# Two attentions, a hex attention and a grouped convolution on one core: group norm moved to GpSimd, attention values on 64-row tiles, one matmul for the group statistics, the last reciprocals on ScalarE

## The chip, the cores and the metric

The kernel runs on one core of a Trainium2 chip. The metric is the device time in microseconds (us), lower is better. The profile shows the core's engines: TensorE (PE; its weight loads are a row of their own, PEld), VectorE (DVE), ScalarE (ACT), GpSimd (POOL) and SyncE (SP), which here only starts transfers.

## The reference

Input x is 8 images of 16 x 16 tokens with 64 channels, all in float32. Four layers follow each other:

```python
# L0: q = relu(x wq + bq), k = relu(x wk + bk) with 8 channels, v = x wv + bv
out = softmax(q k^T) v + x
# L1: h = group_norm(x, 32 groups of 2 channels); q, k, v = h Wq + bq, ...
out = x + (softmax(q k^T / 8) v) Wo + bo
# L2: attention of 8 heads over 7 hexagonal neighbours, then
x = layernorm(x + attn_out); x = layernorm(x + relu(x w1^T + b1) w2^T + b2)
# L3: 1x1 conv, bn, relu, grouped 3x3 conv (32 groups), bn, relu, 1x1 conv
out = relu(h + x)
```

A group of the group norm is two neighbouring channels over all 256 tokens of one image.

## The kernel before

Two images make a pair: their channels lie on partitions 0 to 63 and 64 to 127, tokens along the columns. There are four pairs (`PAIRS`), so xT, yT (after L0), hT (after the group norm) and zT (after L1) have 128 x 256 elements per pair. Each of the first two attentions is made for 8 images, 16 in all, numbered n = 0 to 15; p = n // 2 counts the pairs through both attentions, 0 to 7. For an image the steps are: `scores(p)` (TensorE, for two images), `maxes(n)` (VectorE, L681), `exps(n)` (ScalarE, L448, with the sums), `normalise(n)` (VectorE, L686 and L690), `transposes(n)` (TensorE, L955), `copy_probT(n)` (ScalarE, L455), `attend(p)` (TensorE, L975) and `residual(p)` (VectorE, L700).

Between the two attentions each pair j goes through the group norm: `stats(j)` makes mean and variance of each channel, `group_stats(j)` averages them over the two channels of a group with matmuls (L1012 with the table pairavg, and L1013, with pairdiff, for half the difference of the two means), `group_variance(j)` puts them together on VectorE (L713, L715), GpSimd takes the power -0.5 (L385), `group_norm(j)` writes hT (VectorE, L720). `project1(j)` and `project1_values(j)` make queries, keys and values of L1 from it. The value projections, `project0_values` (L924) for two pairs at once and `project1_values` (L1039) for one, use a block-diagonal weight of 128 x 128 for the two images of a pair; the two images' halves don't mix.

In L2, `key_products(j)` (L265) are products of queries and neighbour keys, `head_sums(j)` sums them per head on TensorE, and for each two pairs gr VectorE makes `shifted_scores(gr)` (L736, L737), ScalarE `hex_exps(gr)`, and VectorE `weights(gr)`: the total over seven neighbours (L742), its reciprocal (L743) and the product (L744). `cast(j)` spreads the weights over the channels on TensorE (L1103) and `weighted_values(j, h)` multiplies them with the values (L753). `squares`, `variance`, `log_variance`, `inverse_std` and `layer_norm` are the layer norm, `feed_forward1` and `feed_forward2` the feed-forward part. TensorE ends with the nine taps of the grouped convolution (L1219).

There is no scheduler: each engine's order is the list of calls at the end of its function, written by hand, and the semaphores named in the code (`wait_ge`) tie the lists together. An instruction that waits stops all that is behind it on its engine. Transfers are started by SyncE (the four parts of xT, pv with the L0 value weights, p2) and ScalarE (p0, p1).

## Time and profile before

| | |
|---|---|
| time, median of 2 runs | 106.85 us (106.46 and 107.25) |
| profiled execution | 107.1 us, span 105.3 us |
| busy TensorE / VectorE / ScalarE / GpSimd | 93.9 / 68.4 / 54.8 / 26.2 us |
| share of the chain that ended last | PE 55%, DVE 18%, ACT 15%, waiting for nothing the profile shows 5%, DMA 3%, POOL 1% |

Busy time of TensorE includes the tail of each matmul, so it is an upper figure. The time is the span and 1.8 us around it. The chain that ended last is followed back from the last instruction, at each step to what released it.

### The profile page before, as it was taken

Reading aid. Unit: us, or ns where it says so; the run is one execution under the profiler, and the core shown is the slowest. Engines: PE = TensorE matmul, PEld = TensorE weight load, DVE = VectorE, ACT = ScalarE, POOL = GpSimd, SP = SyncE. Lnnn points to the kernel's source line nnn. Section 1 sums busy time; section 2 is a strip of 40 time slices with the busy share of each in tenths; the row PEclk is TensorE's granted clock in tenths of the full one; section 3 lists DMA queues with packets and bytes.
Section 4 is the critical chain, followed back from the end, with each engine's and each line's share of the span. In section 5 each row is a group of like instructions: output and inputs, shape, how many; then the busy total and the mean of one; then the engine's idle time right before and its main releaser. Section 6 shows DMA issues by size and latency. Waiting matters only on the chain.

```text
span 105.3 us, 2327 instructions
## 1 busy us (share of the span) xinstructions
PE 93.9 (89%) x882; PEld 49.1 (47%) x882; DVE 68.4 (65%) x165; ACT 54.8 (52%) x146; POOL 26.2 (25%) x50
## 2 busy tenths in 40 slices
PE   6879999999899989899996868898999998999950
PEld 1326876575757465453652424364223231567420
DVE  2016999888989769999999999944453422201270
ACT  4013979479999999963540100272835373201260
POOL 7996000412011910000000746870000202000000
PEclk9999999999999999999999999999999999999999
DMA  2990000000000000000000000000000000000005
GB/s 71 325 431 18 0 0 0 6 0 3 3 0 0 6 0 0 0 0 6 0 0 0 0 0 6 0 0 0 0 0 0 3 6 3 0 6 6 0 0 199
DMA packets 1595, 2.90 MB, mean 28 GB/s; under 512 B 176, under 2 KB 1200, under 8 KB 1584
## 3 DMA queue, kind: packets, MB, share of 16 engines
q1 hardware_dynamic: 1296, 2.22, 5.7%
q10 hardware_dynamic: 288, 0.54, 1.6%
q8 instruction: 7, 0.11, 0.5%
q14 instruction: 4, 0.03, 0.1%
HBM read 2.23 MB, written 0.52 MB: 26 GB/s over the span
## 4 chain that ended last, share of the span: by engine, by line
PE 55%; DVE 18%; ACT 15%; issue 5%; DMA 3%; POOL 1%; ACTq 0%; DVEq 0%
PE psum L1219 10%; ACT prob L448 6%; PE psum L955 4%; PE psum L944 4%; PE psum L1183 4%; PE psum L1103 4%; PE psum L1198 4%; PE psum L913 3%; PE psum L975 3%; DVE nmax L681 3%; DMA p<-in_p 3%; PE psum L1139 3%; DVE probn L690 2%; DVE qkprod L753 2%; PE psum L1165 2%
## 5 line engine op out<-in xcount | busy, mean ns | idle before, releaser
L448 ACT ACTIVATE prob<-psum,nmax 128x256 f32<-128x256 f32 x32 | 14.8, 479 | 2.2 <-DVE nmax L681 2.0
L1219 PE MATMUL psum<-pads,ctaps 32*32 32x512 f32 x288 | 12.0, 595 | 0.0
L681 DVE TENSOR_REDUCE nmax<-psum 128x2 f32<-128x512 f32 x16 | 10.6, 681 | 2.1 <-PE psum L944 2.1
L455 ACT ACTIVATE probT<-psum 128x512 f32<-128x512 f32 x16 | 9.7, 603 | 1.8 <-PE psum L955 1.4
L955 PE MATMUL psum<-pv,probn 128*128 128x128 f32 x64 | 10.4, 285 | 0.1
L690 DVE TENSOR_SCALAR probn<-prob,rrec 128x256 f32<-128x256 f32 x32 | 9.9, 350 | 0.6
L526 ACT ACTIVATE sq<-psum,prep2t 128x512 f32<-128x512 f32 x4 | 2.7, 687 | 13.4 <-PE psum L1140 10.1
L944 PE MATMUL psum<-k,q 32*128 32x256 f32 (+1 forms) x64 | 8.1, 399 | 1.2 <-DVE k L672 0.7
L1219 PEld LDWEIGHTS psum<-pads,ctaps 32*32 32x32 f32 x288 | 6.6, 103 | 5.1 <-issue 2.2
L955 PEld LDWEIGHTS psum<-pv,probn 128*128 128x128 f32 x64 | 6.9, 144 | 4.3 <-issue 3.7
L975 PE MATMUL psum<-probT,v 128*64 128x256 f32 x64 | 8.7, 392 | 0.1
L385 POOL TENSOR_TENSOR grs<-gvar,minus_half 128x1 f32<-128x1 f32 x4 | 2.5, 622 | 21.0 <-DVE gvar L715 21.0
L791 DVE TENSOR_SCALAR ffh<-psum,bnsh 128x256 f32<-128x256 f32 x4 | 1.8, 480 | 8.4 <-PE psum L1219 8.4
L448 ACT ACTIVATION_READ_ACCUMULATOR prob<-psum,nmax 128x1 f32 x32 | 6.8, 213 | 0.0
L944 PEld LDWEIGHTS psum<-k,q 32*128 32x128 f32 (+1 forms) x64 | 5.2, 185 | 3.4 <-ACT q L441 1.5
L1103 PE MATMUL psum<-att,head_cast 32*128 32x448 f32 x32 | 4.1, 583 | 2.6 <-DVE qkprod L753 1.7
L565 ACT ACTIVATE ffh<-psum,bnsh 128x256 f32<-128x256 f32 x4 | 1.7, 469 | 8.5 <-PE psum L1219 8.5
L426 POOL TENSOR_SCALAR x<-xhat,p,b3f 128x512 f32<-128x512 f32 x2 | 1.5, 765 | 17.4 <-DVE xhat L768 17.4
L975 PEld LDWEIGHTS psum<-probT,v 128*64 128x64 f32 x64 | 3.9, 136 | 3.8 <-ACT probT L455 1.7
L768 DVE SCALAR_TENSOR_TENSOR xhat<-psum,prep2t,rstd 128x512 f32<-128x512 f32 x4 | 3.0, 750 | 3.7 <-ACT rstd L538 3.7
L531 ACT ACTIVATE lnv<-psum,epsln 128x512 f32<-128x512 f32 x4 | 2.7, 687 | 4.1 <-PE psum L1165 2.3
L913 PE MATMUL psum<-xT,p 128*64 128x256 f32 x16 | 4.5, 520 | 0.4 <-DMA p<-in_p 0.4
(169 smaller groups left out, 194.3 us busy)
## 6 DMA issues: line engine op xcount, KB each, us to landing
p<-in_p SPq DMA_DIRECT2D x1, 1012.5 KB, 6.2
xT<-in_xT SPq DMA_DIRECT2D x4, 128.0 KB, 3.7
p<-in_p ACTq DMA_DIRECT2D x1, 448.0 KB, 4.0
out_dram<-xT SPq DMA_DIRECT2D x1, 256.0 KB, 2.1
out_dram<-xT SPq DMA_DIRECT2D x2, 128.0 KB, 2.0
pv<-in_pv SPq DMA_DIRECT2D x1, 128.0 KB, 3.9
p<-in_p ACTq DMA_DIRECT2D x1, 74.5 KB, 2.8
```

The lines of the kernel that those rows point to most:

```text
L448: s.activation(prob[:, n % 3, b, :], S_BANK[n % 4][:, b * TOK:(b + 1) * TOK], ACT.Exp, bias=nmax[:, n, b:b + 1], accum_out=rsum[:, n, b:b ...
L455: s.activation(flat(probT[:, n % 4, :, :]), T_BANK, ACT.Copy).then_inc(probT_sb, 1)
L681: v.tensor_reduce(nmax[:, n, :], S_BANK[n % 4].rearrange("p (b m) -> p b m", b=BLK), AX.X, ALU.max, negate=True).then_inc(max_ready, 1)
L690: v.tensor_scalar(probn[:, n % 2, b, :], prob[:, n % 3, b, :], rrec[:, n, b:b + 1], None, ALU.mult).then_inc(norm_done, 1)
L913: ins = mm(L0_BANKS[n][64 * j:64 * j + 64, 0:TOK], table["wqk0"][:, 64 * n:64 * n + 64], xT[:, 2 * gr + j, :], start=True, stop=True)
L944: ins = mm(S_BANK[2 * (p % 2) + i][:, b * TOK:(b + 1) * TOK], q[own, b * 128:b * 128 + 128], k[own, :], start=True, stop=True)
L955: ins = nc.tensor.transpose(T_BANK[:, mb * TOK + b * 128:mb * TOK + b * 128 + 128], probn[:, n % 2, b, mb * 128:mb * 128 + 128], ident)
L975: ins = mm(OUT_BANK[p][64 * i:64 * i + 64, 0:TOK], val[:, 2 * j + mb, 64 * i:64 * i + 64], probT[:, (2 * p + i) % 4, mb, :], start=mb == 0 ...
L1103: mm(bank[CAST_BANK[(2 * j + q // 2) % 3] + q % 2][:, 0:NB * QTOK], head_cast[quarter_rows(q), 2 * q + jp, :], flat(att[quarter_rows(q), g ...
L1183: ins = mm(FF_BANKS[h][i], w1g[own, 128 * h:128 * h + 128], xhat[own, gr, :], start=True, stop=True)
L1198: ins = mm(D_OUT[gr][64 * i:64 * i + 64, :], w2c[:, h, :], hidden[gr][:, h, i, :], start=False, stop=h == FH - 1)
L1219: ins = mm(CONV2_BANKS[c][32 * q:32 * q + 32, :], ctaps[own, t, :], pads[own, c, :, ty:ty + SIDE, tx:tx + SIDE], start=t == 0, stop=t == T ...
```

## The change

The diff has these parts.

- `project0_values` and `project1_values` make eight (four) matmuls on 64 rows in place of four (two) on 128: the two images of a pair lie on the two halves of the array's rows and write to two PSUM banks. The copies to SBUF read both banks. The values of pairs 0 and 1 are made before the first scores.
- The group statistics are one matmul: pairavg against mean and variance, twice, and a subtraction on VectorE of the channel's own numbers and of a constant. It writes four columns.
- hT is written by GpSimd (L387 of the new kernel), behind the power.
- The reciprocals of the L2 totals are made by ScalarE as exp(-ln(total)), in `inverse_totals`.
- pv is fetched by ScalarE's queue; the table pairdiff goes; a second filler matmul of 128 columns stands at the start; one `keep_busy` goes.
- The lists of calls of all engines are changed.

```diff
             for j in range(PAIRS):
                 pool.wait_ge(gvar_ready, j + 1)
                 g.tensor_tensor(grs[:, j:j + 1], gvar[:, j:j + 1], minus_half[:, 0:1], ALU.pow)\
                     .then_inc(grs_ready, 1)
+                pool.wait_ge(grs_ready, j + 1)
+                g.tensor_scalar(hT[:, j, :], yT[:, j, :], gmv[:, j, 2:3], grs[:, j:j + 1],
+                                ALU.subtract, ALU.mult).then_inc(h_ready, 1)
...
+            def inverse_totals(gr):
+                act.wait_ge(hex_total, gr + 1)
+                s.activation(slog[:, gr, :], ssum[:, gr, :], ACT.Ln).then_inc(hex_log, 1)
+                act.wait_ge(hex_log, gr + 1)
+                s.activation(srec[:, gr, :], slog[:, gr, :], ACT.Exp, scale=-1.0).then_inc(hex_inverse, 1)
...
-            def group_norm(j):
-                dve.wait_ge(grs_ready, j + 1)
-                v.tensor_scalar(hT[:, j, :], yT[:, j, :], gmv[:, j, 0:1], grs[:, j:j + 1],
-                                ALU.subtract, ALU.mult).then_inc(h_ready, 1)
...
+            def exp_totals(gr):
+                dve.wait_ge(hex_exp, gr + 1)
+                v.tensor_reduce(ssum[:, gr, :], sexp[:, gr, :, :].rearrange("p k n -> p n k"), AX.X, ALU.add)\
+                    .then_inc(hex_total, 1)
             def weights(gr):
-                dve.wait_ge(hex_exp, gr + 1)
-                done(v.tensor_reduce(ssum[:, :], sexp[:, gr, :, :].rearrange("p k n -> p n k"), AX.X, ALU.add))
-                done(v.reciprocal(srec[:, gr, :], ssum[:, :]))
+                dve.wait_ge(hex_inverse, gr + 1)
...
+            def keep_warm(b):
+                mm(b, zeros[:, 0:128], rep(zeros[:, 0:128], 4), start=True, stop=True)
+                mm(b[:, 0:128], zeros[:, 0:128], zeros[:, 0:128], start=True, stop=True)
...
             def project0_values(gr):
                 pe.wait_ge(tables_in["pv"], 16)
                 if gr:
+                    pe.wait_ge(q0_sb, 2)
                     pe.wait_ge(k0_sb, 2)
-                for j in range(2):
-                    for b in range(BLK):
-                        ins = mm(V0_BANKS[gr][:, (2 * j + b) * 128:(2 * j + b + 1) * 128],
-                                 xT[:, 2 * gr + j, b * 128:b * 128 + 128], table["wv0_bd"],
-                                 start=True, stop=True)
+                for m in range(2 * BLK):
+                    j, b = 2 * gr + m // BLK, m % BLK
+                    for i in range(2):
+                        ins = mm(V0_BANKS[gr][i][:, CH * m:CH * m + CH], xT[HALF[i], j, b * 128:b * 128 + 128],
+                                 table["wv0_bd"][HALF[i], CH * i:CH * i + CH], start=True, stop=True)
                 ins.then_inc(v0_ps, 1)
...
-                mm(O_BANK[:, 0:2], table["pairavg"], mv[:, j, :], start=True, stop=True)
-                mm(O_BANK[:, 2:3], table["pairdiff"], mv[:, j, 0:1], start=True, stop=True)\
+                mm(O_BANK[:, 0:4].rearrange("p (a b) -> p a b", b=2), table["pairavg"], rep(mv[:, j, 0:2], 2),
+                   start=True, stop=True)\
                     .then_inc(gstats_ps, 1)
...
             project0(0)
+            project0_values(0)
             scores(0)
             scores(1)
             project0(1)
-            project0_values(0)
-            prepare()
+            project0_values(1)
             transposes(0)
             scores(2)
             transposes(1)
-            project0_values(1)
+            prepare()
+            attend(0)
             transposes(2)
```

TensorE at the start, before. L913 is project0, L944 scores, L924 project0_values, L983 to L986 prepare and L955 transposes.

```order
L944 MATMUL psum<-k,q 128x256 x3
L913 MATMUL psum<-xT,p 64x256 [waits x_in2,k0_sb,q0_sb]
L913 MATMUL psum<-xT,p 64x256
L913 MATMUL psum<-xT,p 64x256 [waits x_in3]
L913 MATMUL psum<-xT,p 64x256
L924 MATMUL psum<-pv,xT 128x128 [waits pv_in]
L924 MATMUL psum<-pv,xT 128x128 x3
L983 MATMUL psum<-p 128x128 [waits q0_sb,p1_in]
L984 MATMUL psum<-p 128x1
L985 MATMUL psum<-p 128x1
L986 MATMUL psum<-p 128x1
L955 MATMUL psum<-pv,probn 128x128 [waits norm_done]
```

The same place in the new kernel (L917 project0, L949 scores, L930 project0_values, L962 transposes).

```order
L949 MATMUL psum<-k,q 128x256 x3
L917 MATMUL psum<-xT,p 64x256 [waits x_in2,k0_sb,q0_sb]
L917 MATMUL psum<-xT,p 64x256
L917 MATMUL psum<-xT,p 64x256 [waits x_in3]
L917 MATMUL psum<-xT,p 64x256
L930 MATMUL psum<-pv,xT 128x64 [waits k0_sb,q0_sb,pv_in]
L930 MATMUL psum<-pv,xT 128x64 x7
L962 MATMUL psum<-pv,probn 128x128 [waits v0_sb,norm_done]
```

Between project0(1) and the first transposes now stand the values of pairs 2 and 3, which wait for the queries' copy (q0_sb); those of pairs 0 and 1 have gone ahead of the first scores, and prepare goes behind the second transposes.

GpSimd in the middle of the attentions, before.

```order
L385 TENSOR_TENSOR grs<-gvar,minus_half 128x1 [waits gvar_ready]
L389 TENSOR_SCALAR wvo1g<-wvo,p 128x128 [waits prep_act]
L385 TENSOR_TENSOR grs<-gvar,minus_half 128x1 [waits gvar_ready]
L392 TENSOR_SCALAR ob<-wvo,gmv,p 128x1
L385 TENSOR_TENSOR grs<-gvar,minus_half 128x1 [waits gvar_ready] x2
```

And now.

```order
L380 TENSOR_SCALAR wvo1g<-wvo,p 128x128 [waits prep_act]
L384 TENSOR_TENSOR grs<-gvar,minus_half 128x1 [waits gvar_ready]
L387 TENSOR_SCALAR hT<-yT,gmv,grs 128x256 [waits grs_ready]
L384 TENSOR_TENSOR grs<-gvar,minus_half 128x1 [waits gvar_ready]
L387 TENSOR_SCALAR hT<-yT,gmv,grs 128x256 [waits grs_ready]
L390 TENSOR_SCALAR ob<-wvo,gmv,p 128x1
L384 TENSOR_TENSOR grs<-gvar,minus_half 128x1 [waits gvar_ready]
L387 TENSOR_SCALAR hT<-yT,gmv,grs 128x256 [waits grs_ready]
```

Each power is followed by the norm of its pair, and the scaled value weights (wvo1g) come ahead of the first.

VectorE from the last key products on, before.

```order
L265 TENSOR_TENSOR ffh<-q,k 128x768 [waits k2_sb,q2_sb]
L265 TENSOR_TENSOR ffh<-q,k 128x512 x2
L742 TENSOR_REDUCE ssum<-sexp 128x64 [waits hex_exp]
L743 RECIPROCAL srec<-ssum 128x64 [waits dve_step]
L744 TENSOR_TENSOR att<-sexp,srec 128x448 [waits dve_step]
L736 TENSOR_REDUCE smax<-psum 128x64 [waits hexs_ps]
L737 TENSOR_TENSOR sexp<-psum,smax 128x448 [waits dve_step]
```

And now.

```order
L266 TENSOR_TENSOR ffh<-q,k 128x768 [waits k2_sb,q2_sb]
L266 TENSOR_TENSOR ffh<-q,k 128x512 x2
L747 TENSOR_REDUCE ssum<-sexp 128x64 [waits hex_exp]
L741 TENSOR_REDUCE smax<-psum 128x64 [waits hexs_ps]
L742 TENSOR_TENSOR sexp<-psum,smax 128x448 [waits dve_step]
```

The shifted scores of the second group stand directly behind the first total; the first product and the second total follow them, and the second product comes after three blocks of weighted values, where before the whole of weights(1) stood inside the third block.

In the same way scores(4) on TensorE now stands ahead of attend(2) and project1(1), scores(5) behind project1(2), and on ScalarE exps(15) behind queries2(0), keys2(0), copy_probT(13) and values2(0), in front of which it stood. On VectorE normalise(15) stands behind key_products(0).

## Rows read from the trace of the kernel before

**Rows 1.** Busy time by stretch: bounds, length, busy PE, PEld, DVE, ACT, POOL, clock

```profile
32.00:36.00 4.00, 3.88 (x34) 2.79 (x36) 3.77 (x13) 3.86 (x11) 2.23 (x6) 1.00 0.02 4
70.00:80.00 10.00, 9.66 (x60) 3.51 (x52) 4.65 (x9) 4.75 (x8) 0.42 (x2) 1.00 0.00 0
```

**Rows 2.** Timeline of TensorE at the start: start us, length us, instruction, idle before

```profile
3.54 3.42 PE L913 MATMUL psum<-xT,p 128*64 128x256 f32 x8 [0.43 <-DMA p<-in_p]
...
7.71 1.26 PE L944 MATMUL psum<-k,q 32*128 32x256 f32 x16 [0.75 <-DVE k L672]
...
8.90 1.09 PE L913 MATMUL psum<-xT,p 128*64 128x256 f32 x8
...
9.92 1.16 PE L924 MATMUL psum<-pv,xT 128*128 128x128 f32 x8
...
11.29 0.30 PEld L984 LDWEIGHTS psum<-p 128*128 128x128 f32 x2
...
11.51 0.30 PEld L985 LDWEIGHTS psum<-p 128*128 128x128 f32 x2
```

**Rows 3.** Groups of instructions on the page: busy us, mean ns, idle before

```profile
L448 ACT ACTIVATE prob<-psum,nmax 128x256 f32<-128x256 f32 x32 | 14.8, 479 | 2.2 <-DVE nmax L681 2.0
...
L455 ACT ACTIVATE probT<-psum 128x512 f32<-128x512 f32 x16 | 9.7, 603 | 1.8 <-PE psum L955 1.4
...
L690 DVE TENSOR_SCALAR probn<-prob,rrec 128x256 f32<-128x256 f32 x32 | 9.9, 350 | 0.6
```

**Rows 4.** Timeline of VectorE at the start; the last is normalise(2)

```profile
8.85 1.89 DVE L681 TENSOR_REDUCE nmax<-psum 128x2 f32<-128x512 f32 x3 [1.28 <-PE psum L944]
...
13.08 0.68 DVE L677 COPY v<-psum 128x512 f32<-128x512 f32 x1
...
13.69 0.15 DVE L686 RECIPROCAL rrec<-rsum 128x2 f32<-128x2 f32 x1
```

**Rows 5.** Timeline of the first group norm, and the power of the last

```profile
19.65 0.68 POOL L385 TENSOR_TENSOR grs<-gvar,minus_half 128x1 f32<-128x1 f32 x1 [9.96 <-DVE gvar L715]
...
20.21 0.71 POOL L389 TENSOR_SCALAR wvo1g<-wvo,p 128x128 f32<-128x128 f32 x1
20.36 0.41 DVE L720 TENSOR_SCALAR hT<-yT,gmv,grs 128x256 f32<-128x256 f32 x1
...
33.77 0.55 POOL L385 TENSOR_TENSOR grs<-gvar,minus_half 128x1 f32<-128x1 f32 x1 [4.36 <-DVE gvar L715]
```

**Rows 6.** Timeline of GpSimd: elementwise work with one and with two operations

```profile
6.24 0.94 POOL L372 TENSOR_SCALAR wqk1g<-p 128x256 f32<-128x256 f32 x1
...
83.59 0.76 POOL L426 TENSOR_SCALAR x<-xhat,p,b3f 128x512 f32<-128x512 f32 x1 [13.17 <-DVE xhat L768]
```

**Rows 7.** Timeline: scores(4), and the first key products

```profile
24.95 1.13 PE L944 MATMUL psum<-k,q 64*128 64x256 f32 x8
...
43.42 1.56 DVE L265 TENSOR_TENSOR qkprod<-q,k 128x768 f32<-128x768 f32 x2
```

**Rows 8.** Timeline from the last key products to the first layer norm

```profile
52.20 2.18 DVE L265 TENSOR_TENSOR ffh<-q,k 128x768 f32<-128x768 f32 x3 [0.17 <-ACT k L490]
...
54.30 0.91 DVE L742 TENSOR_REDUCE ssum<-sexp 128x64 f32<-128x448 f32 x1
...
55.25 0.55 DVE L743 RECIPROCAL srec<-ssum 128x64 f32<-128x64 f32 x1
55.84 0.62 DVE L744 TENSOR_TENSOR att<-sexp,srec 128x448 f32<-128x448 f32 x1
...
57.68 3.32 DVE L753 TENSOR_TENSOR qkprod<-psum,v 128x384 f32<-128x384 f32 x8
...
63.53 0.34 PEld L1103 LDWEIGHTS psum<-att,head_cast 32*128 32x128 f32 x8 [1.82 <-DVE att L744]
...
71.08 0.75 DVE L768 SCALAR_TENSOR_TENSOR xhat<-psum,prep2t,rstd 128x512 f32<-128x512 f32 x1 [1.54 <-ACT rstd L538]
```

More of the change, by code:

```diff
@@ L569, in _ @@
             exps(0)
+            exps(1)
             queries0(1)
-            exps(1)
+            copy_probT(0)
             exps(2)
-            copy_probT(0)
+            copy_probT(1)
             exps(3)
             prepared_act()
-            copy_probT(1)
+            exps(4)
             copy_probT(2)
-            exps(4)
             copy_probT(3)
@@ L581, in _ @@
             copy_probT(4)
+            exps(6)
             queries1(0)
+            keys1(0)
             copy_probT(5)
-            keys1(0)
-            values1(0)
-            exps(6)
             exps(7)
-            keys1(1)
-            queries1(1)
             copy_probT(6)
             exps(8)
+            values1(0)
+            copy_probT(7)
+            queries1(1)
+            keys1(1)
+            exps(9)
             values1(1)
-            copy_probT(7)
-            exps(9)
-            exps(10)
-            queries1(2)
             copy_probT(8)
             keys1(2)
+            queries1(2)
+            exps(10)
             values1(2)
@@ L615, in _ @@
             values2(0)
+            exps(15)
             values2(1)
@@ L800, in _ @@
             keys0(0)
+            values0(0)
             maxes(0)
             maxes(1)
+            keys0(1)
+            normalise(0)
+            normalise(1)
             maxes(2)
-            normalise(0)
-            keys0(1)
+            values0(1)
             maxes(3)
-            normalise(1)
-            values0(0)
             normalise(2)
+            maxes(4)
             normalise(3)
-            maxes(4)
-            maxes(5)
-            values0(1)
             residual(0)
@@ L816, in _ @@
             normalise(4)
+            maxes(5)
             group_variance(0)
+            maxes(6)
             normalise(5)
-            group_norm(0)
             residual(1)
             stats(1)
-            maxes(6)
+            normalise(6)
+            maxes(7)
             group_variance(1)
-            maxes(7)
-            group_norm(1)
-            residual(2)
-            normalise(6)
-            stats(2)
             maxes(8)
             normalise(7)
+            residual(2)
+            stats(2)
+            normalise(8)
+            group_variance(2)
             maxes(9)
-            group_variance(2)
-            normalise(8)
-            group_norm(2)
-            maxes(10)
             residual(3)
@@ L838, in _ @@
             normalise(9)
-            normalise(10)
+            maxes(10)
             group_variance(3)
             maxes(11)
-            group_norm(3)
+            normalise(10)
             maxes(12)
             normalise(11)
-            normalise(12)
             residual(4)
             maxes(13)
+            normalise(12)
             maxes(14)
@@ L1038, in project1_values @@
                 for b in range(BLK):
-                    ins = mm(W_BANK[0][:, b * 128:b * 128 + 128],
-                             hT[:, j, b * 128:b * 128 + 128], wvo1g[:, :], start=True, stop=True)
+                    for i in range(2):
+                        ins = mm(W_BANK[i][:, CH * b:CH * b + CH], hT[HALF[i], j, b * 128:b * 128 + 128],
+                                 wvo1g[HALF[i], CH * i:CH * i + CH], start=True, stop=True)
                 ins.then_inc(qkv1_ps, 1)
@@ L1254, in _ @@
             transposes(1)
-            project0_values(1)
+            prepare()
+            attend(0)
             transposes(2)
-            attend(0)
+            scores(3)
             transposes(3)
-            scores(3)
             group_stats(0)
@@ L1265, in _ @@
             group_stats(1)
-            project1_values(0)
-            attend(2)
-            project1(1)
             scores(4)
             transposes(6)
+            attend(2)
+            project1_values(0)
+            transposes(7)
+            project1(1)
             group_stats(2)
+            attend(3)
             project1_values(1)
-            transposes(7)
+            transposes(8)
+            project1(2)
             scores(5)
-            attend(3)
-            project1(2)
-            transposes(8)
+            group_stats(3)
             project1_values(2)
-            group_stats(3)
             transposes(9)
             scores(6)
+            project1(3)
             transposes(10)
-            project1(3)
             attend(4)
@@ L1293, in _ @@
             project2_queries_values(1)
+            project2_keys(1)
             attend(6)
[L1295 removed]
             transposes(14)
             project2_queries_values(2)
+            transposes(15)
             project2_keys(2)
[L1299 removed]
+            attend(7)
             head_sums(0)
[L1301 removed]
             head_sums(1)
@@ L1312, in _ @@
             cast(1)
-            keep_busy()
             keep_busy()
@@ L1421, in packed_inputs @@
     part["pairavg"][:, :] = np.kron(np.eye(64), np.full((2, 2), 0.5))
-    part["pairdiff"][:, :] = np.kron(np.eye(64), np.array([[0.5, -0.5], [-0.5, 0.5]]))
     part["mean64"][:, :] = np.kron(np.eye(2), np.full((64, 64), 1.0 / CH))
```

116 lines of the change are left out of this document (57 added, 59 removed).

## The prediction

> **What bounds the kernel now.** I read the busy time by stretch first, then the timeline around each edit, then the groups by line. In the attention part (about 12 to 44 us) three engines are close to full at once: in the stretch shown VectorE has 3.77 us of 4, ScalarE 3.86, TensorE 3.88 [rows 1]. None bounds alone; what counts is in which order the three hand work to each other. The second row shows another regime: from 70 us on TensorE has 9.66 of 10 us, and it keeps that until the end, while VectorE and ScalarE are half idle [rows 1]. So a saving on VectorE is worth something before about 70 us only, and TensorE's work after it is the same in both kernels.
>
> Round costs, which I use as slots. One normalise is a reciprocal of 0.16 us and two halves that start 0.27 apart and last 0.35: 0.80 us [rows 3, 4]. Three maxes take 1.89: 0.63 each [rows 4]. The exps of one image are two of 0.48, which overlap a little: 0.90; a copy of transposed weights is 0.60 [rows 3]. Scores and attend: 0.85 of stream and 0.2 until the result is there (1.13 or 1.08 for eight instructions); transposes 0.45 and 0.2.
>
> **Values on 64-row tiles: zero.** Before, four matmuls of 128 columns are eight instructions in 1.16 us [rows 2]. The new form has eight matmuls of 64 columns, in two halves of the array that can run side by side, so the streamed columns of each half are halved. But the last rows of the same group show matmuls with a single moving column, and they start 0.22 us apart, two instructions each, 0.11 apiece [rows 2]. That is a 128-column weight load, and the 128-column matmul has the same pace (eight in 0.95 plus the end). Each half of the new form still needs eight loads of 128 columns: 8 x 0.11 = 0.9 us. I take no change for both attentions; the bounds are +0.1 (twice the instructions) and -0.43 for each of two and -0.21 for each of four blocks.
>
> **Group statistics by one matmul.** One of two matmuls goes, two load-bound instructions: 0.22 us [rows 2] on TensorE, four times, and 0.22 off each chain to the group norm. It is real and small: the chain's next wait is VectorE's turn.
>
> **The start.** Here I follow the new order by hand. project0(0) ends at 6.96 as before [rows 2]. The values of pairs 0 and 1 now fill TensorE's gap up to the first scores, so these start at 7.7 as before; VectorE copies the values (0.68, [rows 4]) before the scores are ready. The maxes 0 and 1 end at 10.1, keys 10.5, normalise(0) 11.4 and normalise(1), whose exps now come straight behind the first ones on ScalarE, 12.25. But ScalarE then has queries0(1) (done 11.85), behind it copy_probT(0), and behind that exps(2). TensorE has project0_values(1), which waits for queries0(1), ahead of transposes(0): 11.9 + 0.9 = 12.8, transposes done 13.4, copy done 14.0. Only now exps(2) runs, to 14.95, and ScalarE stood idle for 1.5 us. VectorE does maxes(2), values0(1), maxes(3) meanwhile and is idle from 14.2. Normalise(2) starts at 14.95 where it started at 13.69 [rows 4]: 1.26 late, with one copy of values (0.68) already done that before came later. Net **+0.6 us**.
>
> **Group norm on GpSimd.** It takes 0.41 us from VectorE four times [rows 5]: 1.65 us. On GpSimd there is no row of this form and size. The nearest in form, two operations on 512 columns, takes 0.76, so half of that, 0.38, is the floor; the nearest in size, one operation on 256, takes 0.94 [rows 6]; the one on 128 columns directly behind the power takes 0.71 [rows 5]. I take 0.75, the ends 0.38 and 1.1 (0.94 plus the 0.15 by which the power is slower, 0.68 against 0.55, where VectorE is on SBUF data beside it [rows 5]). The chain from the group variance to the normed tile grows from 1.2 us (19.57 to 20.77) to 0.1 + 0.65 + 0.75 = 1.5. The new matmul wait is not new on TensorE, but behind project1(0) stand transposes(5) and group_stats(1), and these wait with it.
>
> **From 15 us to the key products.** Continuing slot by slot: attend(0) at 15.6, residual and stats of pair 0 to 18.4, its variance at 20.25 (maxes(5) now comes ahead of it), the normed tile 21.8, project1(0) done 22.5, keys and queries copied 23.95. scores(4) no longer stands behind project1(1), which waited for the second group norm: it runs at 24.0 where it ran at 24.95 [rows 7], one us earlier. This is the order's one large gain. It is given back: scores(5) comes behind project1(2), whose tile waits for values1(1), and runs at about 31.2; VectorE waits for it from 31.65 to 32.2. Then variance(3) 33.3, normed tile 34.8, project1(3) 35.4, normalise(10) 34.75, scores(7) 38.6 to 39.65, normalise(13) 41.9, normalise(14) 43.15. Before, all sixteen were normalised when the key products began at 43.42 [rows 7]; now they begin 0.27 earlier with one normalise (0.80) to come: **+0.5 us** in all, so the stretch itself returns only 0.1. VectorE's 1.65 us have gone into its waits, for scores(4) and scores(5), and exps(15) is late as well (44.8).
>
> **Key products to weights.** normalise(15) is behind residual(6) and key_products(0); transposes(15), attend(7), the last residual follow at 50.1, and key_products(3) ends at 54.75 where it ended at 54.38 [rows 8]: **+0.4 us**.
>
> **Last reciprocals on ScalarE.** VectorE loses two reciprocals of 0.55 and one completion wait each: the old weights run from 54.30 to 56.47, 2.17, of which the total is 0.91 and the product 0.63 [rows 8]. ScalarE gets two functions on 64 columns, no row of it; its smallest are about 0.2 to 0.3, so 0.6 with the hand-over. For the first group shifted_scores(1) (1.27) hides it, for the second three blocks of weighted values do. If they did not, 0.6 each would show. From the end of key_products(3) to cast(2), before: 54.38 to 63.53, 9.15 [rows 8]. After: total 0.92, wait for head_sums(3) 0.35 (its matmuls start only when the products end; before, weights(0) covered that), shifted scores 1.27, product 0.65, total 0.95 (cast(0) runs beside it), three blocks of weighted values at 1.22 (eight instructions, two blocks and two thirds, take 3.32 [rows 8]) = 3.66, product 0.65, hand-over 0.05: 8.5. The stage is worth **-0.7 us**, less than the 2 x 0.58 that leave VectorE, since the first total no longer hides head_sums(3).
>
> **Behind it.** VectorE stood idle for 1.54 us before the first layer norm [rows 8], which hangs on cast(2), cast(3), squares(0). It shifts with them. The moved feed-forward blocks keep TensorE back to back by my count: feed_forward2(0, 0) at 3.2 us behind the first block needs a relu that is ready at 1.8, feed_forward1(1, 0) at 5.1 a layer norm ready at 4.3. One keep_busy less, norm_weights ahead of squares(0), the smaller table, the values table on ScalarE's DMA queue (needed at 7 us, where 3.9 us to landing from 1.2 gives 5.1): nothing, each beside longer work. Zero.
>
> **Sum.** Front +0.5, to the end of the key products -0.1, so +0.4; the weights stage -0.7; the rest 0: -0.3 us. The profiled execution was 107.1 us with a span of 105.3, so 106.8 with 105.0. The two timed runs have a median of 106.85, which gives 106.5.
>
> **Rivals.** (1) VectorE is the bound after all, and what leaves it comes through: 1.65 + 2 x 0.58 = 2.8 us, so 104.0. For it: 3.77 of 4 us. Against it: ScalarE is as full in the same row and loses nothing.
> (2) The clock. project0(0) is eight instructions in 3.42 us, the same eight take 1.09 at 8.90 [rows 2], so up to 7 us TensorE goes at the lower of its two levels although the clock column prints 1.00; ahead of it stood 0.43 us without a matmul, which the added filler of 128 columns closes. If the upper level came with it, the second half would wait for its input at 5.00 and end at 6.05: 0.9 less, 105.6.
> (3) The tiles do run at half cost: 2 x 0.43 + 4 x 0.21 = 1.7 us of TensorE, of which perhaps a third lies on the path: 106.0. For it: sixteen instructions on 32-row tiles took 1.26 us [rows 2], so loads of different row groups do run together. The Trainium skill's page TensorE: Matmul & The Clock Gate (section Measured speedup vs the span model) gives packed row tiles about three times the throughput for four tiles at 512 columns; by that rule the block would halve; no row here has it at 64 columns.
> (4) Slower: the group norm on GpSimd, at L387 of the new kernel. At 1.1 us instead of 0.75 the first and the fourth tile, on which TensorE waits, come 0.35 later each, and scores(4), scores(7) and everything behind with them; with exps(15), which ScalarE now has behind three other copies, 0.5 late in its turn: -0.3 + 0.7 + 0.5 = +0.9, so 107.8. It decides from about 0.9 us per tile. For it: 0.94 and 0.71 for one operation. The Trainium skill's GPSIMD Engine Reference (section Key points) holds VectorE to be about twice as fast elementwise and says that the two share SBUF interfaces when VectorE reads two SBUF inputs or runs in a two-port mode; the power's 0.68 against 0.55 agrees in sign.
>
> **Chances.** The forecast 0.38, (1) 0.20, (2) 0.14, (3) 0.06, (4) 0.22. A change below 2% (2.1 us) is about what a measurement of this kernel can't tell from none. Only (1) is beyond it on the fast side: 0.20; beyond 109.0 lies only a small part of (4): 0.05; within 0.75. The range goes from just above (1)'s 104.0, whose chance is spread on both sides, to (4): 104.3 to 108.0.
>
> **What would show it.** Eight (or sixteen) instructions of the values in about 1.1 us: the tiles right, in 0.6: wrong. normalise(2) at 14.9 and ScalarE idle before it. The normed tile 0.75 us on GpSimd. scores(4) at 24.0. The key products starting near 43.2 with one normalise behind. cast(2) at 63.1 or 63.2. project0(0) ending well before 6.9 would be the clock. I am wrong if small waits that a count by slots doesn't see add up over sixteen images, in either direction.

## The result: 114.77 us, slower by 7%, outside the range

The changed kernel takes 114.77 us (median of 11 runs, 113.36 to 117.14); the kernel before took 106.98 in ten runs on the same chip. The ratio is 1.0702, with a 95% interval of 1.0654 to 1.075. Forecast were 106.5 us and a range up to 108.0, with 0.05 for this side: the prediction was wrong. (The ratios here and below leave out, for either kernel, runs more than 1.5% above its fastest; the medians hold all runs.) The profiled execution took 116.83 us with a span of 114.7 us; its mean granted clock was 0.896, and the other runs had 0.896 to 0.97. From the mean clock follows how long the lower level lasted, 2 x (1 - clock) x span: 23.9 us in the profiled execution, which is what its rows show (17.1 + 6.8), and in the others 6.9 to 23.9 us; in ten of the twelve it is 17 us or more. The slowest, 117.14 us, has only 6.9 us of it. What it lost besides is not shown; e5 below shows that a clock printed as 1.00 can go with half pace.

The first thing to read is the page's line of the granted clock, in 40 slices of 2.9 us:

```profile
PEclk9999755555899999999999656999999999999999
```

Before, no slice was under 9. The windows show the same with the busy times (columns as in [rows 1], then the DMA share and GB/s):

```profile
7.00:12.00 5.00, 2.90 (x39) 1.94 (x38) 4.13 (x11) 2.30 (x9) 3.21 (x5) 1.00 0.32 136
12.00:16.00 4.00, 4.00 (x25) 2.78 (x24) 2.69 (x7) 1.51 (x5) 0.00 (x0) 0.59 0.00 0
16.00:20.00 4.00, 4.00 (x20) 2.85 (x19) 1.39 (x5) 3.00 (x12) 0.75 (x1) 0.50 0.02 4
20.00:24.00 4.00, 4.00 (x18) 2.84 (x17) 2.24 (x7) 0.63 (x2) 0.00 (x0) 0.50 0.00 0
24.00:28.00 4.00, 3.44 (x17) 1.86 (x21) 2.01 (x7) 2.99 (x10) 1.80 (x2) 0.50 0.00 0
28.00:32.00 4.00, 3.71 (x28) 2.60 (x20) 2.87 (x10) 2.92 (x8) 1.16 (x2) 0.78 0.00 2
...
60.00:64.00 4.00, 3.51 (x36) 2.40 (x32) 3.76 (x6) 2.13 (x6) 0.20 (x1) 0.99 0.00 0
64.00:68.00 4.00, 2.93 (x12) 1.41 (x12) 2.86 (x6) 2.09 (x6) 0.00 (x0) 0.50 0.00 0
68.00:72.00 4.00, 4.00 (x19) 1.68 (x21) 2.51 (x7) 0.00 (x0) 2.36 (x5) 0.66 0.00 0
```

From about 12.7 to 29.8 us TensorE ran at 1.2 instead of 2.4 GHz, and again from about 63.9 to 70.7 us. From 16 to 24 us it is the only full engine: VectorE has 3.63 us of 8 where [rows 1] showed three engines side by side. The first fall stands behind a stretch in which TensorE had little to do (2.90 us of 5). The second stands behind a wait of 0.49 us and some short blocks, but TensorE was still busy for 3.51 us of 4; the longer wait of 1.07 us begins at 64.1, when the clock is already down. The timeline of TensorE at the start answers to [rows 2]:

```profile
3.76 2.41 PE L917 MATMUL psum<-xT,p 128*64 128x256 f32 x8 [0.22 <-DMA p<-in_p]
6.10 1.11 PE L930 MATMUL psum<-pv,xT 64*128 64x64 f32 x16
7.13 1.16 PE L949 MATMUL psum<-k,q 32*128 32x256 f32 x16
8.22 1.09 PE L917 MATMUL psum<-xT,p 128*64 128x256 f32 x8
11.42 1.11 PE L930 MATMUL psum<-pv,xT 64*128 64x64 f32 x16 [2.10 <-ACT q L439]
12.46 0.92 PE L962 MATMUL psum<-pv,probn 128*128 128x128 f32 x4
13.31 2.08 PE L949 MATMUL psum<-k,q 32*128 32x256 f32 x8
...
30.49 1.13 PE L949 MATMUL psum<-k,q 64*128 64x256 f32 x8 [0.29 <-ACT k L473]
```

The fifth row is project0_values(1). It waits for queries0(1) (L439), and TensorE is empty for 2.10 us. One and a quarter microseconds after the hole ends the clock is down: the next scores take 2.08 us where eight such instructions took 1.13 [rows 7]. scores(4), the last row, comes at 30.49; [rows 7] had it at 24.95. VectorE's row that answers to [rows 4], normalise(2), is still where it was forecast (14.95):

```profile
14.96 0.17 DVE L696 RECIPROCAL rrec<-rsum 128x2 f32<-128x2 f32 x1 [1.11 <-ACT prob L446]
```

TensorE (first fence) and VectorE (second) around the second fall, down to the first layer norm, answer to [rows 8]:

```profile
62.19 0.96 PE L1091 MATMUL psum<-ffh,p 128*32 128x448 f32 x8 [0.49 <-DVE ffh L266]
...
65.18 1.88 PE L1112 MATMUL psum<-att,head_cast 32*128 32x448 f32 x8 [1.07 <-DVE att L752]
66.98 2.08 PE L1129 MATMUL psum<-zeros 128*128 128x256 f32 x4
68.99 1.87 PE L1112 MATMUL psum<-att,head_cast 32*128 32x448 f32 x8
```

```profile
59.98 2.16 DVE L266 TENSOR_TENSOR ffh<-q,k 128x768 f32<-128x768 f32 x3
...
67.09 2.35 DVE L761 TENSOR_TENSOR qkprod<-psum,v 128x384 f32<-128x384 f32 x6 [1.03 <-PE psum L1112]
70.93 1.22 DVE L761 TENSOR_TENSOR qkprod<-psum,v 128x384 f32<-128x384 f32 x3 [1.49 <-PE psum L1112]
...
80.78 0.75 DVE L776 SCALAR_TENSOR_TENSOR xhat<-psum,prep2t,rstd 128x512 f32<-128x512 f32 x1 [1.55 <-ACT rstd L544]
```

cast(0) and cast(1) (L1112) take 1.88 and 1.87 instead of 1.03, with fillers of zeros between them at half pace as well, and VectorE waits 1.03 + 1.49 us for them. The first layer norm stands at 80.78, 9.70 later than in [rows 8], which is all of the growth of the span (9.4). Against the forecast the path is 6.5 late at scores(4) (30.49 for 24.0), 7.4 at the end of the key products (59.98 + 2.16 = 62.1 for 54.75), and 10.0 at cast(2) (73.16 for 63.1).

### The profile page after: what moved, and what is told of

It reads as the page before. It is cut to its first block, busy times and chain, and to the rows that moved or that the text cites. A ratio compares the mean times of both kernels' runs of the same rounds, so it can differ in the third digit from the quotient of the medians.

```text
span 114.7 us, 2380 instructions
## 1 busy us (share of the span) xinstructions
PE 102.0 (89%) x906; PEld 54.4 (47%) x906; DVE 67.3 (59%) x159; ACT 57.2 (50%) x150; POOL 31.3 (27%) x54
## 3 DMA queue, kind: packets, MB, share of 16 engines
HBM read 2.16 MB, written 0.52 MB: 23 GB/s over the span
## 4 chain that ended last, share of the span: by engine, by line
PE 62%; DVE 19%; ACT 7%; issue 4%; DMA 3%; POOL 2%; ACTq 0%; DVEq 0%
PE psum L1228 9%; PE psum L962 7%; PE psum L949 6%; PE psum L982 5%; PE psum L1112 5%; DVE qkprod L266 4%; PE psum L1207 3%; DVE ffh L266 3%; PE psum L1192 3%; ACT prob L446 3%; DMA p<-in_p 3%; PE psum L1148 2%; PE psum L1035 2%; PE psum L917 2%; DVE nmax L691 2%
## 5 line engine op out<-in xcount | busy, mean ns | idle before, releaser
L962 PE MATMUL psum<-pv,probn 128*128 128x128 f32 x64 | 13.0, 337 | 0.8 <-ACT probT L453 0.8
L962 PEld LDWEIGHTS psum<-pv,probn 128*128 128x128 f32 x64 | 8.3, 166 | 6.6 <-issue 4.5
L982 PE MATMUL psum<-probT,v 128*64 128x256 f32 x64 | 10.5, 455 | 0.5 <-DVE gmv L723 0.3
L949 PE MATMUL psum<-k,q 32*128 32x256 f32 (+1 forms) x64 | 9.8, 466 | 0.3 <-ACT k L473 0.3
L1112 PE MATMUL psum<-att,head_cast 32*128 32x448 f32 x32 | 5.8, 807 | 1.7 <-DVE att L752 1.7
L949 PEld LDWEIGHTS psum<-k,q 32*128 32x128 f32 (+1 forms) x64 | 6.0, 219 | 2.1 <-issue 1.6
L982 PEld LDWEIGHTS psum<-probT,v 128*64 128x64 f32 x64 | 4.5, 156 | 3.9 <-issue 1.8
L761 DVE TENSOR_TENSOR qkprod<-psum,v 128x256 f32<-128x256 f32 (+1 forms) x12 | 4.8, 459 | 2.5 <-PE psum L1112 2.5
L416 POOL TENSOR_TENSOR avsum<-qkprod 128x256 f32<-128x256 f32 x4 | 2.9, 728 | 7.8 <-DVE qkprod L761 7.8
```

The costliest lines, as they stand in the source:

```text
L761: v.tensor_tensor(products[j][:, k0:k1, 128 * h:128 * h + 128], cast_half(2 * j + h)[:, k0:k1, :, :], hexview(v2, j, HEX_RUNS[r], SIDE // ...
L949: ins = mm(S_BANK[2 * (p % 2) + i][:, b * TOK:(b + 1) * TOK], q[own, b * 128:b * 128 + 128], k[own, :], start=True, stop=True)
L962: ins = nc.tensor.transpose(T_BANK[:, mb * TOK + b * 128:mb * TOK + b * 128 + 128], probn[:, n % 2, b, mb * 128:mb * 128 + 128], ident)
L982: ins = mm(OUT_BANK[p][64 * i:64 * i + 64, 0:TOK], val[:, 2 * j + mb, 64 * i:64 * i + 64], probT[:, (2 * p + i) % 4, mb, :], start=mb == 0 ...
L1112: mm(bank[CAST_BANK[(2 * j + q // 2) % 3] + q % 2][:, 0:NB * QTOK], head_cast[quarter_rows(q), 2 * q + jp, :], flat(att[quarter_rows(q), g ...
```

## Experiments

Theories after the result. **A, the holes:** the order leaves two stretches in which TensorE is nearly empty, and after each the granted clock falls. **B, the tiles:** the values on 64-row tiles have something to do with the fall. **C, the work:** the group norm on GpSimd or the late order is dear in itself.

**e1_fill_start** fills the first hole of the changed kernel:

```
             project0(1)
+            fill(4)
             project0_values(1)
```

`fill(4)` waits for the copy of the first values and then makes four matmuls of 256 columns on zeros.

> The changed kernel with four filler matmuls of 256 columns on TensorE between project0(1) and project0_values(1), where its trace shows 2.10 us without a matmul before the granted clock falls to the lower level (12.7 to 29.8 us). Theory A (the hole that the new start order makes lets the clock fall, and the low clock is the loss): the clock stays at the upper level until about 60 us, scores(4) comes near 24 us instead of 30.5, the time falls by some 6 us, to 108 to 109. Theory B (the 64-row tiles set it off, whatever the gap): the clock falls all the same and the time stays at 114 to 115. Theory C (the order is slow in itself): the clock stays up and the time falls by less than 2 us.

**e2_fill_both** does this and fills the stretch around the first cast:

```
+            pe.wait_ge(k2_sb, PAIRS)
+            keep_busy()
+            keep_busy()
             cast(0)
+            keep_busy()
```

> The first experiment and three more fillers around cast(0), where the clock of the changed kernel falls a second time (63.9 to 70.7 us), behind a stretch with 0.5, 0.7 and 1.1 us gaps. Theory A: no low stretch before the last 10 us, about 2 us less than the first experiment, 106 to 107. Theory B: no better than the first. Theory C: within 1 us of the first.

**e3_start_before** is the changed kernel with the start (up to scores(3)) in the old order on all three engines and layer 0's values on 128 rows. **e4_values128** keeps the new order and only puts layer 0's values back on 128 rows.

> The changed kernel with the old start on all engines (L0 values in 128-row form, old order up to the first group statistics) and everything else as changed. Theory A: no hole, no low clock until 60 us, time 108 to 109 if the second fall remains, 106 to 107 if it does not. Theory B: the same, since the tiles of L0 are gone, so this run separates A and B from C only. Theory C (the rest of the order costs it): still above 112.

> The changed kernel with the L0 values in 128-row form, the new order kept, so the hole of 2.1 us stays. Theory A: the clock falls near 12.7 us as in the changed kernel, 114 to 115 us. Theory B: the clock stays up, 108 to 109 us. Theory C: 113 to 115 us with the clock up.

Measured, beside a kernel before of 108.62 us on this chip (19 runs): e1 110.17 us (4 runs, 108.09 to 114.0; ratio 1.0124, 0.9916 to 1.0332), e2 108.22 (10 runs; 1.0084, 1.004 to 1.0127), e3 108.42 (10 runs; 0.9962, 0.9904 to 1.0019), e4 114.19 (4 runs, 110.66 to 114.39). Windows of e1 (first fence) and e4 (second):

```profile
12.00:32.00 20.00, 17.54 (x156) 12.19 (x154) 15.96 (x49) 15.93 (x51) 6.77 (x8) 1.00 0.01 2
...
60.00:64.00 4.00, 4.00 (x16) 1.69 (x12) 2.57 (x7) 1.20 (x4) 1.78 (x3) 0.50 0.01 4
```

```profile
12.00:16.00 4.00, 4.00 (x20) 2.85 (x19) 2.73 (x7) 1.51 (x5) 0.00 (x0) 0.54 0.00 0
16.00:28.00 12.00, 11.44 (x56) 7.38 (x54) 5.64 (x18) 6.61 (x23) 2.54 (x3) 0.50 0.00 1
```

In e1's profiled run the first fall is gone and the second is still there (58.3 to 65.1 us); in e2's both are gone (clock 1.0 throughout, span 106.0). By the medians the changed kernel is 7.8 us above its kernel before, e1 1.6 above its own, and e2 0.4 below it; by the ratios they are 7.0, 1.2 and 0.8% above. Either way the first hole is worth some 6 us. What the second fall costs is read better from rows: cast(0) to cast(2) takes 7.98 us in e1 (59.35 to 67.33) and 5.79 in e2 (58.69 to 64.48), so 2.2 us. That the fillers at the casts cure it is less firm: three of e1's four runs have a clock under 0.99, and still two of e2's ten (0.984, some 3.5 us at the lower level).

In e4 project0_values(1) stands behind the same hole of 2.10 us, on whole columns of the array, and the clock is down from about 12.3 to 29.4 us: the tiles are not needed for the fall, and B is refuted. Of e4's four runs one, the fastest, has a clock of 0.969, which leaves room for 6.7 us only, so the long fall doesn't come each time.

e3's runs fall into two groups, and its median lies between them. Five have spans of 105.0 us and a mean clock of 0.993 to 0.995; five have spans of 107.6 to 109.0 at 0.968 or 0.969, where in the profiled one the clock is down about 23 to 27 and 61 to 64 us, the latter around the casts. So the new order behind the start can drop the clock by itself, and in two places. TensorE ahead of the first of these falls:

```profile
20.95 0.43 PE L1031 MATMUL psum<-hT,wqk1g 64*64 64x256 f32 x1 [0.93 <-POOL hT L387]
...
23.34 2.08 PE L947 MATMUL psum<-k,q 64*128 64x256 f32 x8 [0.79 <-ACT k L473]
```

It waits 0.93 us for GpSimd's first group norm and 0.79 for the keys made from it, ahead of scores(4), and the fall is there. At the same two places TensorE waits 0.56 and 0.79 in e1 and e2, whose profiled runs have no fall there, and 0.21 us for the norm in the kernel before. Whether the wait for GpSimd sets off e3's fall was not tested.

**e5_before_hole** cuts a hole into the kernel before. **e13_warm_hole**, run later, does the same in the kernel of e10_warm_start, below, whose clock is up early:

```
             project0(1)
+            pe.wait_ge(k0_sb, 2)
             project0_values(0)
```

> The kernel before with one wait more on TensorE: project0_values(0) waits for the keys of pairs 2 and 3, which makes a gap of about 1.9 us (9.9 to 11.9) where none was. Theory A (a gap of this size at this place lets the clock fall): a low stretch begins near 12.5 us and the time rises by 3 us or more, far beyond the gap's own 1 us. Rival D (the clock fell for what the changed kernel does there, not for the gap; the first four runs tell tiles and order apart, not the gap by itself in the old kernel): clock stays up, the time rises by 0 to 1 us.

> e10_warm_start with one wait added on TensorE: project0_values(0) waits for both keys0 evictions, so TensorE stands idle some 2 us between 9 and 12 us, with everything else as before. If a hole of 2 us alone drops the granted clock, its column falls to 0.5 right after it for 5 to 17 us, as in the changed kernel, and the median is 3 to 7 us above e10_warm_start's. If the fall needs what the new order puts behind the hole too, the clock stays at its upper level and the kernel is 0 to 1.5 us above e10_warm_start's.

e5 gave 109.69 us (5 runs, 109.6 to 114.63; before on this chip 108.86; ratio 1.0119, 0.9959 to 1.0278). No run has a mean clock under 0.994, so none shows the fall that was expected. The profiled run, one of the two long ones, could not show it: its clock had not come up yet when the hole came. Whether that holds for the other four is not on record. The rows are e5's first projections and scores, and later ones (L975 is attend):

```profile
4.04 2.99 PE L913 MATMUL psum<-xT,p 128*64 128x256 f32 x8 [0.93 <-DMA p<-in_p]
7.78 2.20 PE L944 MATMUL psum<-k,q 32*128 32x256 f32 x16 [0.75 <-DVE k L672]
9.91 1.98 PE L913 MATMUL psum<-xT,p 128*64 128x256 f32 x8
...
17.38 2.08 PE L944 MATMUL psum<-k,q 32*128 32x256 f32 x8
22.89 1.08 PE L975 MATMUL psum<-probT,v 128*64 128x256 f32 x8
```

That pace (1.98 for the eight that take 1.09 in [rows 2]) is still there at 17.38 us and gone at 22.89, and all along the clock column prints 1.00. e13 is the cleaner test, since with e10's start the clock is up before the hole in the profiled runs. It gave 111.09 us (10 runs, 108.6 to 112.68). Its row behind the hole, in the profiled run, whose clock stayed up:

```profile
11.61 1.16 PE L926 MATMUL psum<-pv,xT 128*128 128x128 f32 x8 [1.86 <-DVE k L672]
```

Four of the ten runs have spans of 106.7 to 107.4 with a mean clock of 0.997 or more, six have 109.0 to 110.8 at 0.953 to 0.966. e10_warm_start, which is the same kernel without the hole, has no run under 0.992. So a hole of 1.9 us costs about 2 us by itself, and in six runs of ten the clock is lower as well, for some 3 us more. The expected 3 to 7 us came as a median of 4.1. Where the clock fell in those six runs no trace shows, since the profiled one is not among them. A holds for the first hole, with two additions: whether the clock falls varies from run to run, and in the changed kernel there was a low stretch in all twelve executions (clocks of 0.97 or less), of 17 us at this place in the profiled one. For the second fall it is shown only in part, as said above.

**e6_norm_dve** is e2 with the group norm back on VectorE, and **e9_before_norm_pool** is the kernel before with the group norm moved to GpSimd and nothing else. **e12_pool_mult_add** is e2 with another pair of operations on GpSimd, so that its output is no group norm:

```
                 g.tensor_scalar(hT[:, j, :], yT[:, j, :], gmv[:, j, 2:3], grs[:, j:j + 1],
-                                ALU.subtract, ALU.mult).then_inc(h_ready, 1)
+                                ALU.mult, ALU.add).then_inc(h_ready, 1)
```

> The changed kernel with all fillers, and with the group norm back on VectorE, in the new order. On GpSimd one tile took 1.22 us, on VectorE 0.41. Theory E (the four GpSimd tiles are on the chain): 0.5 to 1.5 us faster than the version with all fillers (its undisturbed runs 108.1), so 106.6 to 107.6. Rival F (VectorE's time is worth as much as the chain's): within 0.3 us of it.

> The kernel before with the group norm on GpSimd, order unchanged otherwise. Each chain to the normed tile becomes 0.8 us longer, VectorE is 1.65 us freer. Theory E: 0.5 to 1.5 us slower. Rival F: 0.3 us slower to 0.5 faster. If the longer wait of TensorE ahead of project1(0), some 1.5 us, is a gap that lets the clock fall, 3 us slower or more.

> The kernel with both holes filled (e2_fill_both), in which GpSimd's group norm of 128 x 256 takes a multiplication and an addition in place of a subtraction and a multiplication, so that its output differs. If the pair of operations, or its two scalar columns, set the 1.22 us, this instruction falls towards 0.5 us (the 0.76 us for 512 columns of the multiply-add of line 426, at half its length, with what is fixed in it). If it is the type and place of its operands, it stays at 1.2 us.

e6: 108.14 us (10 runs; ratio 1.0053, 0.9989 to 1.0117), about e2's 108.22, each on its own chip. e9: 110.83 (4 runs, 108.84 to 111.36), but its profiled run was at half pace still at 9.91 us (the second projection takes 1.98), so it says nothing exact of the group norm; no run of it has a mean clock under 0.997, so the fall that was thought possible didn't come. e12: 107.41, one run. GpSimd's timeline in e2 (first fence) and e12 (second), the power and the group norm of the first tile:

```profile
19.68 0.57 POOL L384 TENSOR_TENSOR grs<-gvar,minus_half 128x1 f32<-128x1 f32 x1 [2.64 <-DVE gvar L725]
20.36 1.22 POOL L387 TENSOR_SCALAR hT<-yT,gmv,grs 128x256 f32<-128x256 f32 x1
```

```profile
19.93 0.57 POOL L384 TENSOR_TENSOR grs<-gvar,minus_half 128x1 f32<-128x1 f32 x1 [2.63 <-DVE gvar L725]
20.61 0.55 POOL L387 TENSOR_SCALAR hT<-yT,gmv,grs 128x256 f32<-128x256 f32 x1
```

The pair of operations sets the time: the same operands, shapes and place give 1.22 us for subtract and multiply, 0.55 for multiply and add. The start of the instruction behind the second norm (L390) agrees: it comes 1.20 us after the norm's start in e2 (24.77 to 25.97) and 0.53 in e12 (25.00 to 25.53). The first key products of e2 (first fence) and e12 (second):

```profile
44.21 2.16 DVE L266 TENSOR_TENSOR qkprod<-q,k 128x768 f32<-128x768 f32 x3
```

```profile
43.55 2.16 DVE L266 TENSOR_TENSOR qkprod<-q,k 128x768 f32<-128x768 f32 x3
```

e12 is 0.66 us ahead there, although it was 0.25 behind at the first power (19.93 for 19.68).

**e7_late_act** is the kernel before with the reciprocals on ScalarE, the new late order and three fillers around cast(0). **e10_warm_start** is the kernel before with two fillers of 128 columns, one in the warm-up and one behind the first projection; **e11_warm_late_stats** adds e7's late part and the group statistics by one matmul:

```
                     mm(b, zeros[:, 0:128], rep(zeros[:, 0:128], 4), start=True, stop=True)
+                    mm(b[:, 0:128], zeros[:, 0:128], zeros[:, 0:128], start=True, stop=True)
...
             project0(0)
+            mm(bank[5][:, 0:128], zeros[:, 0:128], zeros[:, 0:128], start=True, stop=True)
             scores(0)
```

> The kernel before with the last reciprocals on ScalarE, the new order from the last key products to squares(0), and three fillers around cast(0), nothing else. By the prediction's term: 0.7 us faster than before. Rival: the second clock fall comes here too, then 1 us slower or more; or the loss of cover for head_sums(3) is larger than thought, then no change.

> The kernel before with two fillers of 128 columns added on TensorE, one in the warm-up and one between project0(0) and scores(0), at a cost of 0.05 to 0.15 us each. If when the clock is first granted is what spreads the times of the kernel before (spans of 105.1 and 107.2 us), it is granted by 7.0 us, the profiled span is 105.0 to 105.5, and the median is 0.5 to 1.5 us below that of the kernel before on this chip. If the fillers make no difference to that, the two medians are within 0.3 us and the spread is the same.

> The same start, with the last reciprocals on ScalarE in the order of the changed kernel, fillers on TensorE around cast(0), and the group statistics by one matmul; the group norm stays on VectorE, layer 0's values stay on 128 rows, and the start keeps its order. If these parts of the change are worth what the prediction said (0.7 us for the reciprocals), the median is 0.5 to 1.0 us below e10_warm_start's, near 105.5 to 106.0. If they are worth nothing once no hole stands in TensorE's row, it is within 0.3 us of e10_warm_start's.

e7: 108.22 us (10 runs; ratio 0.9956, 0.9863 to 1.0048), an interval that holds both no difference and the forecast 0.7 us. e10: 107.02 (6 runs) beside 108.96 for the kernel before (17 runs), ratio 0.9822, 0.9771 to 0.9872, more than the 0.5 to 1.5 us expected. e11: 106.57 (6 runs, 105.85 to 106.91), ratio 0.9762, 0.9712 to 0.9813; it has the lowest median of all versions. The start of e10:

```profile
3.94 2.42 PE L915 MATMUL psum<-xT,p 128*64 128x256 f32 x8 [0.40 <-DMA p<-in_p]
6.29 0.49 PE L1249 MATMUL psum<-zeros 128*128 128x128 f32 x2
7.12 1.32 PE L946 MATMUL psum<-k,q 32*128 32x256 f32 x16 [0.34 <-DVE k L672]
```

The weights stage in e10 (first fence) and e11 (second), VectorE and GpSimd at the second product with the reciprocals:

```profile
61.90 0.63 DVE L744 TENSOR_TENSOR att<-sexp,srec 128x448 f32<-128x448 f32 x1
...
62.94 0.46 POOL L420 TENSOR_TENSOR avsum<-qkprod 128x128 f32<-128x128 f32 x1 [1.69 <-DVE qkprod L753]
...
63.01 1.03 PE L1105 MATMUL psum<-att,head_cast 32*128 32x448 f32 x8 [1.39 <-DVE qkprod L753]
```

```profile
62.00 1.04 DVE L757 TENSOR_TENSOR att<-sexp,srec 128x448 f32<-128x448 f32 x1
62.51 0.85 POOL L422 TENSOR_TENSOR avsum<-qkprod 128x128 f32<-128x128 f32 x1
...
63.10 1.03 PE L1119 MATMUL psum<-att,head_cast 32*128 32x448 f32 x8 [0.21 <-DVE att L757]
```

The key products end at 53.82 us in e10 and 54.27 in e11, cast(2) starts at 63.01 and 63.10: 9.19 and 8.83 us. The stage returns 0.36 us, and the medians 0.45, just under the expected 0.5 to 1.0. e7 has the same 8.83 (54.58 to 63.41) against the 9.15 of the kernel before.

## Why the prediction was wrong, step by step

**The start: the step that failed.** The forecast found the wait: TensorE's project0_values(1) for queries0(1), and normalise(2) at 14.95 (it came at 14.96). It priced it as waiting alone, +0.6 us, and so put what the wait does to TensorE's pace at nothing, without a reason. What it did not ask is what an engine whose pace depends on its own work does after standing idle for 2.10 us. The price was the 17 us at half pace behind it: 6.5 us at scores(4), some 6 in e1's comparison. Rival (2) had the clock as something that could only rise sooner. The hit at normalise(2) is in part luck: queries0(1) was done 0.5 us sooner than counted (11.32 for 11.85), since the clock had come up sooner, and transposes(0) took 0.92 us instead of 0.64, since it fell again. Without the fall, in e2, normalise(2) comes at 14.40. The Trainium skill's TensorE: Matmul & The Clock Gate (section HAM oscillation — how this bites in real kernels) describes this kind of failure, TensorE made to wait for a DMA between bursts and starting each next burst at the lower clock. The runs agree in kind: here a wait of 2.10 us for ScalarE is enough, and the burst behind it starts at the upper level and loses it 1.3 us later.

**What the fall costs, in the rows above:** scores 2.08 for 1.13 us, attend and transposes likewise, in a stretch in which three engines were equally full at the upper clock [rows 1]. Seventeen us at half pace lose at most 8.5 us of work; 6.5 of them stand at scores(4), so most of what TensorE loses comes through.

**The late order: the same step again, and a term mis-sized.** From the end of the key products to cast(2) 8.5 us were forecast for 9.15. In the changed kernel it is 11.0 us (62.14 to 73.16), in e1 the same (56.30 to 67.33). e4 has this order too, without e2's fillers at the casts and, in its profiled run, without the second fall:

```profile
59.78 2.16 DVE L266 TENSOR_TENSOR ffh<-q,k 128x768 f32<-128x768 f32 x3
```

```profile
70.71 1.03 PE L1110 MATMUL psum<-att,head_cast 32*128 32x448 f32 x8 [0.60 <-DVE att L750]
```

That is 8.77 us (61.94 to 70.71). So the second fall costs 2.2 us, the order itself returns 0.4, and with fillers (e7, e11) it returns 0.3 to 0.4. Why the clock falls here stays open: TensorE's waits ahead of cast(0) are 0.49 and 1.07 us in the changed kernel and 0.49 and 1.11 in e4, which keeps its clock. What is missing of the 0.7 is a term that was mis-sized: the second product takes 1.04 us, and was taken at 0.65, by [rows 8]. In the new order GpSimd's sums run beside it, and its 0.46 became 0.85 too; the first product, with GpSimd idle, still takes 0.61 to 0.62. The functions on ScalarE took 0.26 us each, 0.6 with the hand-over as assumed. In the Trainium skill's GPSIMD Engine Reference (section Key points) stands the reason that fits, that the two engines share their SBUF interfaces when VectorE reads two inputs from SBUF, as this product does; that it is this and not the order is not tested here.

**Group norm on GpSimd: mis-sized.** Taken at 0.75 us between 0.38 and 1.1, measured at

```profile
L387 POOL TENSOR_SCALAR hT<-yT,gmv,grs x4: 1222/1227/1232, 25.4 to 41.5; 128x256 f32<-128x256 f32 x4
```

outside both ends. The floor of 0.38 had been worked out from a multiply-add, which takes 0.55 at this size; subtract and multiply is another price. Rival (4) had the place and the sign, and its threshold of 0.9 us was passed: e12 puts the difference of 0.67 us per tile at 0.66 us at the key products, or 0.9 with its later start (one profiled run each). Beside the holes it is small. In e2 scores(4) comes at 24.02, where 24.0 was forecast, but with a start half a us ahead. From normalise(2) (at 14.40) to the key products e2 takes 29.8 us where 28.2 were forecast (14.95 to 43.15); by e12 GpSimd has perhaps a third of these 1.6 us (an estimate: 0.66 us for 0.67 per tile, and the tile was taken 0.47 too short); the rest was not taken apart.

**Rival (1), VectorE as the bound:** fallen at its price. e6 puts four group norms, 1.65 us, back on VectorE and the median stays (108.14 for 108.22, on two chips). The chain gets shorter in the same edit, by 0.8 us a tile, and e12 puts a gain of 0.66 to 0.9 us on that, so a part of VectorE's 1.65 us may still come through; the run doesn't separate the two.

**Rival (2), the clock sooner:** true, and hidden by the falls. project0(0) took 2.41 us instead of 3.42 and ended 0.79 us sooner (6.17 for 6.96), near the rival's 0.9; in e2 it took 1.70. When the clock comes up varies from run to run, in the kernel before as well: its runs on the later chips have spans from 105.1 to 107.9 us, all with a printed clock of 1.00. Of the four profiled kernels without the second filler at the start (before, e5, e7, e9) two, e5 and e9, still had half pace in the second projection; of the ten with it none had. The wait ahead of the first projection was 0.43, 0.93, 0.84 and 0.86 us in the four and at most 0.57 in the ten, but it doesn't sort them alone: e7 waited 0.84 us and was at full pace by its second projection. e10 has the fillers and nothing else, and is 1.8% faster. The gain should have been seen as a change of its own.

**Rival (3) and the tiles: zero, as forecast.** Sixteen instructions take 1.11 us where eight took 1.16 [rows 2], and their weight loads take 0.97 of it, near the 0.9 counted.

**Group statistics:** one matmul instead of two is in e11, too small to be told apart there.

**The order without its holes** is 0.7 us slower than before (e2's span 106.0, before 105.3), where -0.3 was forecast, and that with a clock that came up sooner in e2: its normalise(2) is 0.55 ahead of the count. The order's own error is thus 1.0 us by the span and some 1.5 with that head start, an estimate. By its ratio of 1.0084 e2 would stand near 107.8 us, still inside the range. A good part of it is the start: e3, with the old start and the rest new, has five runs with spans of 105.0 us, 1.0 below e2, though when their clocks came up is not on record.

**Two small slips of the count** change nothing: the power is 0.13 us slower beside VectorE (0.68 for 0.55), not 0.15, and 8.5 us behind 54.75 give 63.25 for cast(2), not 63.1 or 63.2.

The prediction looked at what waits for what and at how long; it gave no chance to a wait that changes the pace of what follows it.

## What to carry to other kernels

Before moving work off or around TensorE, list the stretches in which it would be empty, and treat each of a microsecond or two as a possible loss of half its speed over many microseconds behind it; a handful of matmuls on zeros in such a stretch cost next to nothing (four in 1.99 us here, inside a wait that was there anyway: from the end of project0(1) to project0_values(1) it is 2.11 us with and without them). Compare kernels by several runs with their clocks, since the same hole cost some 2 us in four runs and 5 in the other six (e13). And take the price of a GpSimd instruction only from a row with the same two operations.

## What the runs showed of the hardware beyond that

- Early in an execution the clock column can read 1.00 at half pace: e5 shows the eight instructions of its second projection in 1.98 us under it, and 1.09 is their time at the upper level. The duration of a known block of matmuls tells the clock there, the column doesn't.
- A gap alone does not decide: e10 has waits of 0.34 and 1.39 us without a fall, e13 has 1.86 with a lower clock in six runs of ten, the changed kernel 2.10 with a low stretch in all of twelve. With waits of 0.49 and 1.1 us ahead of cast(0), e1 and the changed kernel have a fall there and e4 has none.
- GpSimd, 128 x 256 fp32: subtract and multiply 1.22 us, multiply and add 0.55.
- VectorE's product of two SBUF operands, 128 x 448: 0.63 us alone, 1.04 beside a GpSimd sum, which itself goes from 0.46 to 0.85 (e10 and e11).
